# State-space layer on eight cores: the prefix output summed over positions instead of through a copied-out state

## The edit

The B tile is no longer transposed. Its eight chunks of columns (seven earlier ones and the own) are each multiplied with C of the own chunk, so the turn banks hold products of B and C, 128 earlier positions by 128 own positions for each chunk. These are split in a high and a low part, as B was. The sum for each pair of hidden tiles runs over the earlier positions with these as one side, and so gives the prefix part of y at once. The state, its copy by ScalarE and the product with C are gone; VectorE scales each pair out of the misc bank, in place of each half group. y_off has two slots, and some waits and aliases follow the new names.

```diff
 def mid_jobs(k):
-    jobs += [("state", p) for p in pair_at(k, 5) if p % 4 != 1]
+    jobs += [("past", p) for p in pair_at(k, 5) if p % 4 != 1]
...
 def end_jobs(k):
-    jobs += [("diag", h) for h in half_at(k, 4)] + [("state", p) for p in pair_at(k, 4) if p % 4 == 1]
-    jobs += [("c", g) for g in b_at(k, 0)] + [("off", h) for h in half_at(k, 5)]
+    jobs += [("diag", h) for h in half_at(k, 4)] + [("past", p) for p in pair_at(k, 4) if p % 4 == 1]
+    jobs += [("c", g) for g in b_at(k, 0)]
...
-LAST_JOBS = [("turn", N_TILES - 2), ("dec", 2 * H2), ("dec", 2 * H2 + 1), ("off", H1), ("state", PAIRS - 2), ("turn", N_TILES - 1),
-             ("gate", H2), ("yt", H1), ("state", PAIRS - 1), ("diag", H2), ("off", H2), ("out", H1), ("yt", H2), ("out", H2)]
+LAST_JOBS = [("turn", N_TILES - 2), ("dec", 2 * H2), ("dec", 2 * H2 + 1), ("past", PAIRS - 2), ("turn", N_TILES - 1),
+             ("gate", H2), ("yt", H1), ("past", PAIRS - 1), ("diag", H2), ("out", H1), ("yt", H2), ("out", H2)]
...
-            def state_out(p):
-                act.wait_ge(state_done, p + 1)
-                if p >= 2:
-                    act.wait_ge(off_done, p // 2)
-                nc.scalar.activation(state[:, p % 2 * 256:p % 2 * 256 + 256],
-                                     misc_bank[MISC_JOBS.index(("state", p)) % 2][:, 0:256], ACT.Copy).then_inc(state_ready, 1)
...
-            def from_state(h):
-                dve.wait_ge(off_done, h + 1)
+            def from_past(p):
+                h, part = p // 2, slice(p % 2 * 256, p % 2 * 256 + 256)
+                dve.wait_ge(past_done, p + 1)
                 dve.wait_ge(ecs_ready, 1)
-                if h:
-                    dve.wait_ge(ysum_ready, h)
-                by_head = ecs[:, h * HALF_HEADS:(h + 1) * HALF_HEADS].unsqueeze(2).to_broadcast([P, HALF_HEADS, HEAD_DIM])
-                src = misc_bank[MISC_JOBS.index(("off", h)) % 2]
-                nc.vector.tensor_tensor(y_off[:, :].rearrange("p (e d) -> p e d", e=HALF_HEADS),
-                                        src[:, :].rearrange("p (e d) -> p e d", e=HALF_HEADS), by_head, ALU.mult).then_inc(off_ready, 1)
+                if h >= 2:
+                    dve.wait_ge(ysum_ready, h - 1)
+                by_head = ecs[:, 4 * p:4 * p + 4].unsqueeze(2).to_broadcast([P, 4, HEAD_DIM])
+                src = misc_bank[MISC_JOBS.index(("past", p)) % 2]
+                nc.vector.tensor_tensor(y_off[:, h % 2, part].rearrange("p (e d) -> p e d", e=4),
+                                        src[:, 0:256].rearrange("p (e d) -> p e d", e=4), by_head, ALU.mult).then_inc(off_ready, 1)
...
             for k in range(N_TILES):
                 for h in half_at(k, 5):
                     within_chunk(h)
-                for h in half_at(k, 6):
-                    from_state(h)
...
                 if k == N_TILES - 1:
                     within_chunk(H1)
+                for p in pair_at(k, 5):
+                    from_past(p)
                 for h in yt_at(k, 1):
                     low_part(h)
                 if k:
                     taps(k)
...
-                for c in range(PRE if is_b(k) else CHUNKS):
-                    ins = nc.tensor.transpose(turn_bank[c // 4][:, c % 4 * P:c % 4 * P + P], src[:, c * P:c * P + P], ident[:, :])
                 if is_b(k):
+
                     pe.wait_ge(c_ready, g + 1)
-                    ins = nc.tensor.matmul(turn_bank[1][:, (PRE - 4) * P:], src[:, OWN:], c_feat[:, g % 2, :], start=True, stop=True)
+                    for c in range(CHUNKS):
+                        ins = nc.tensor.matmul(turn_bank[c // 4][:, c % 4 * P:c % 4 * P + P], src[:, c * P:c * P + P],
+                                               c_feat[:, g % 2, :], start=True, stop=True)
+                else:
+                    for c in range(CHUNKS):
+                        ins = nc.tensor.transpose(turn_bank[c // 4][:, c % 4 * P:c % 4 * P + P], src[:, c * P:c * P + P], ident[:, :])
                 ins.then_inc(turn_done, 1)
 
-            def prefix_state(p):
+            def from_prefix(p):
                 g = p // 4
-                dst = misc("state", p)
-                pe.wait_ge(blo_ready, g + 1)
+                dst = misc("past", p)
+                pe.wait_ge(sclo_ready, g + 1)
                 pe.wait_ge(hslo_ready, 2 * p + 2)
-                three_passes(dst[:, 0:2 * P], [lambda c: b_hi[:, g % 2, c, :], lambda c: b_lo[:, g % 2, c, :]],
-                             [lambda c: hs_hi[:, p % 2, c, :], lambda c: hs_lo[:, p % 2, c, :]], PRE).then_inc(state_done, 1)
+                three_passes(dst[:, 0:2 * P], [lambda c: sc_hi[:, g % 2, c, :], lambda c: sc_lo[:, g % 2, c, :]],
+                             [lambda c: hs_hi[:, p % 2, c, :], lambda c: hs_lo[:, p % 2, c, :]], PRE).then_inc(past_done, 1)
...
-            def from_state(h):
-                dst = misc("off", h)
-                pe.wait_ge(state_ready, 2 * h + 2)
-                nc.tensor.matmul(dst[:, :], c_feat[:, h // 2 % 2, :], state[:, :], start=True, stop=True).then_inc(off_done, 1)
```

More of the change, by code:

```diff
@@ L197, in build @@
         sums.close()
-        b_hi = sb("b_hi", [P, 2, PRE, STATE], F32R)
-        b_lo = sb("b_lo", [P, 2, PRE, STATE], F32R)
-        state = sb("state", [P, HALF_CH])
+        sc_hi = sb("sc_hi", [P, 2, PRE, P], F32R)
+        sc_lo = sb("sc_lo", [P, 2, PRE, P], F32R)
         cb = sb("cb", [P, 2, P])
@@ L203, in build @@
         d_row = sb("d_row", [P, HEADS])
-        y_off = sb("y_off", [P, 512])
+        y_off = sb("y_off", [P, 2, HALF_CH])
         gate = sb("gate", [P, 512])
@@ L227, in build @@
         a_row = cs_rest
-        x1_t = y_off
-        s_down_b = state[:, :]
+        x1_t = sq
+        s_down_b = y_off[:, H1 % 2, :]
         f_silu = decay[:, 0, :]
@@ L306, in build @@
         turn_done = sem("turn_done")
-        bhi_ready = sem("bhi_ready")
-        blo_ready = sem("blo_ready")
+        schi_ready = sem("schi_ready")
+        sclo_ready = sem("sclo_ready")
         cb_ready = sem("cb_ready")
@@ L312, in build @@
         hslo_ready = sem("hslo_ready")
-        state_done = sem("state_done")
-        state_ready = sem("state_ready")
+        past_done = sem("past_done")
         dec_done = sem("dec_done")
@@ L326, in build @@
         diag_ready = sem("diag_ready")
-        off_done = sem("off_done")
         off_ready = sem("off_ready")
@@ L382, in out_parts @@
                 return flat(w_hi[:, slot, :, :]), flat(w_lo[:, slot, :, :])
-            return flat(b_hi[:, (GROUPS - 2) % 2, 0:4, :]), flat(b_lo[:, (GROUPS - 2) % 2, 0:4, :])
+            return flat(sc_hi[:, (GROUPS - 2) % 2, 0:4, :]), flat(sc_lo[:, (GROUPS - 2) % 2, 0:4, :])
         def tap_col(g, ct, tap):
@@ L485, in _ @@
                 sp.dma_start(f_raw[:, i, :, :], w_ffn[i]).then_inc(f_loaded[i], 16)
-            sp.wait_ge(state_done, PAIRS)
+            sp.wait_ge(past_done, PAIRS)
             for i in range(F_IN_H, I_TILES):
                 sp.dma_start(f_raw[:, i, :, :], w_ffn[i]).then_inc(f_loaded[i], 16)
-            sp.wait_ge(off_done, HALVES)
+            sp.wait_ge(ysum_ready, H1 + 1)
             sp.dma_start(s_down_b, s_down.partition_broadcast(P)).then_inc(s_down_loaded, 16)
@@ L567, in hidden_lo @@
                 if p >= 2:
-                    pool.wait_ge(state_done, p - 1)
+                    pool.wait_ge(past_done, p - 1)
                 part = slice(m % 2 * P, m % 2 * P + P)
@@ L579, in gated @@
                 pool.wait_ge(diag_ready, h + 1)
-                pool.wait_ge(off_ready, h + 1)
+                pool.wait_ge(off_ready, 2 * h + 2)
                 yh = y[:, h % 2, :]
-                nc.gpsimd.tensor_tensor(yh, yh, y_off[:, :], ALU.add).then_inc(ysum_ready, 1)
+                nc.gpsimd.tensor_tensor(yh, yh, y_off[:, h % 2, :], ALU.add).then_inc(ysum_ready, 1)
                 pool.wait_ge(ysum_ready, h + 1)
@@ L724, in c_first_tap @@
                 if g >= 2:
-                    act.wait_ge(off_done, 2 * (g - 1))
+                    act.wait_ge(turn_done, (g - 2) * GROUP_TILES + 1)
                 src = misc_bank[MISC_JOBS.index(("c", g)) % 2]
@@ L732, in c_silu, with scores_high @@
                 nc.scalar.activation(c_feat[:, g % 2, :], c_feat[:, g % 2, :], ACT.Silu).then_inc(c_ready, 1)
-            def b_high(g):
+            def scores_high(g):
                 act.wait_ge(turn_done, g * GROUP_TILES + 1)
                 if g >= 2:
[L737 to L740, removed]
+                    act.wait_ge(past_done, 4 * (g - 1))
+                nc.scalar.activation(flat(sc_hi[:, g % 2, 0:4, :]), turn_bank[0][:, :], ACT.Copy)
+                nc.scalar.activation(flat(sc_hi[:, g % 2, 4:PRE, :]), turn_bank[1][:, 0:(PRE - 4) * P], ACT.Copy)\
+                  .then_inc(schi_ready, 1)
             def hidden_hi(m):
@@ L745, in hidden_hi @@
                 if p >= 2:
-                    act.wait_ge(state_done, p - 1)
+                    act.wait_ge(past_done, p - 1)
```

(44 more changed lines are left out.)

## The program it belongs to

```python
hBC = silu(causal_conv(hBC, conv_w, conv_b))      # hid, B and C
dt = softplus(dt + dt_bias)
hid_dt = hid * dt[..., None]
M = einsum('bcihn,bcjhn->bcijh', Ch, Bh) * L      # within the chunk
Y_diag = einsum('bcijh,bcjhp->bcihp', M, hc)
decay_states = exp(A_cs[..., -1:] - A_cs)
states = einsum('bclhn,bhcl,bclhp->bchpn', Bh, decay_states, hc)
prev_states = einsum('bhij,bjhpn->bihpn', decay_chunk, states_cat)[:, :-1]
Y_off = einsum('bclhn,bchpn,bhcl->bclhp', Ch, prev_states, exp(A_cs))
y = Y_diag + Y_off + D_res
yg = y * silu(gate)       # then a norm per group, out_proj, residual, layer norm
...                       # then a gated feed-forward part and a layer norm
```

## Baseline

| | before |
|---|---|
| median of 3 runs | 791.46 us |
| the three runs | 790.88, 791.46, 888.62 us |
| span of the profiled execution (the slowest core) | 790.3 us |
| spans of the 8 cores | 785.3 to 790.4 us |
| TensorE (PE) busy | 760.4 us, 96% |
| VectorE (DVE) busy | 537.3 us, 68% |
| ScalarE (ACT) busy | 476.8 us, 60% |
| GpSimd (POOL) busy | 456.3 us, 58% |
| TensorE from 40 to 670 us | busy 628.19 of 630 us, granted clock 1.00 |
| TensorE from 720 to 790 us | busy 55.15 of 70 us, granted clock 0.92 |

### One profiled run, no edit

How to read it: one execution, slowest core, us unless ns; L and a number is a source line. 1 busy time by engine, 2 the same in 40 slices (tenths; PEclk the granted TensorE clock), 3 DMA queues, 4 the chain that set the end, 5 groups by cost and what they waited for, 6 DMA issues and landing times.

```text
span 790.3 us, 12123 instructions; the slowest of 8 cores (785.3 to 790.4 us)
## 1 busy us (share of the span) xinstructions
PE 760.4 (96%) x4366; PEld 645.3 (82%) x4382; DVE 537.3 (68%) x769; ACT 476.8 (60%) x726; POOL 456.3 (58%) x331
## 2 busy tenths in 40 slices
PE   5999999999999999999999999999999999996896
PEld 5777888888888888888888888888888888785784
DVE  2798766676766877586847776686757776578533
ACT  4867567574848466565748565666658474746440
POOL 4543857585746666584838666484748565557300
PEclk9999999999999999999999999999999999999899
DMA  6402033223242114023232214213222323015920
GB/s 169 157 18 74 23 84 103 72 81 94 52 124 81 57 38 148 27 80 94 81 94 81 67 34 141 52 55 94 86 89 80 84 58 113 27 35 152 304 97 13
DMA packets 35002, 67.52 MB, mean 85 GB/s; under 512 B 5096, under 2 KB 5480, under 8 KB 34944
## 3 DMA queue, kind: packets, MB, share of 16 engines
q1 hardware_dynamic: 34944, 66.76, 28.6%
HBM read 66.38 MB, written 0.36 MB: 84 GB/s over the span
## 4 chain that ended last, share of the span: by engine, by line
PE 82%; DVE 7%; issue 6%; ACT 2%; DMA 2%; SPq 1%; POOL 0%; POOLq 0%; DVEq 0%; ACTq 0%
PE proj L1218 47%; PE misc L1218 15%; PE turn L1330 7%; PE misc L1360 4%; DVE conv L958 2%; PE misc L1382 2%; PE misc L1384 2%; PE misc L1383 2%; PE misc L1367 2%; DMA w_raw<-in_w 2%; DVE mix L1055 1%; PE misc L1373 1%; PE misc L1307 1%; PE misc L1351 1%; DVE e_t L948 0%
## 5 line engine op out<-in xcount | busy, mean ns | idle before, releaser
L958 DVE SCALAR_TENSOR_TENSOR conv<-proj,par,conv 128x1023 f32<-128x1023 f32 (+2 forms) x216 | 276.6, 1281 | 137.0 <-ACT conv L714 131.8
L1218 PE MATMUL proj<-h_hi,w_hi 128*128 128x512 f32 x584 | 243.0, 416 | 1.8 <-DVE h_lo L934 1.4
L1218 PE MATMUL proj<-h_hi,w_lo 128*128 128x512 f32 x584 | 230.7, 395 | 0.0
L1218 PE MATMUL proj<-h_lo,w_hi 128*128 128x512 f32 x584 | 230.6, 395 | 0.0
L541 POOL TENSOR_TENSOR w_lo<-w_raw,w_hi 128x512 fp32r<-128x512 f32 x72 | 94.6, 1314 | 215.6 <-ACT w_hi L665 215.5
L714 ACT ACTIVATE conv<-proj,par 128x1024 f32<-128x1024 f32 x72 | 86.9, 1206 | 108.0 <-PE proj L1218 108.0
L570 POOL TENSOR_TENSOR hs_lo<-hs_f,hs_hi 128x896 fp32r<-128x896 f32 x63 | 134.9, 2141 | 9.3 <-ACT hs_hi L748 8.6
L1218 PEld LDWEIGHTS proj<-h_hi,w_hi 128*128 128x128 f32 x584 | 109.7, 188 | 28.8 <-issue 4.2
L1218 PEld LDWEIGHTS proj<-h_hi,w_lo 128*128 128x128 f32 x584 | 109.6, 188 | 26.5
L1218 PEld LDWEIGHTS proj<-h_lo,w_hi 128*128 128x128 f32 x584 | 109.9, 188 | 25.0 <-issue 3.4
L720 ACT ACTIVATE conv<-conv 128x1024 f32<-128x1024 f32 x72 | 76.3, 1060 | 68.0 <-DVE conv L958 67.3
(11 more groups left out here) (181 smaller groups left out, 1138.3 us busy)
## 6 DMA issues: line engine op xcount, KB each, us to landing
w_raw<-in_w SPq DMA_DIRECT2D x72, 256.0 KB, 4.6
g_raw<-in_w SPq DMA_DIRECT2D x64, 256.0 KB, 4.2
wo_raw<-out_w SPq DMA_DIRECT2D x60, 256.0 KB, 2.8
f_raw<-w_ffn SPq DMA_DIRECT2D x11, 768.0 KB, 12.6
xs<-x SPq DMA_DIRECT2D x4, 512.0 KB, 7.9
w_c<-in_w SPq DMA_DIRECT2D x8, 256.0 KB, 4.5
w_raw<-out_w SPq DMA_DIRECT2D x4, 256.0 KB, 6.2
mix<-in_w SPq DMA_DIRECT2D x1, 256.0 KB, 10.8
```

The costliest lines, as they stand in the source:

```text
L958: nc.vector.scalar_tensor_tensor(dst[:, back:], src[:, 0:TOKENS - back], tap_col(g, ct, TAPS - 1 - back), dst[:, back:], ALU.mult, ALU.add)\
L1218: ins = nc.tensor.matmul(out_ap, lhs[a](i), rhs[b](i), start=j == 0, stop=j == len(products) - 1)
```

## A guess before measuring

The prediction took TensorE, busy 96% of the span, to set the time. From 791.5 us it took 7.5 us net of TensorE instructions and 1 us in the tail, giving 783 us, range 780 to 788.

## Measured

Run time went down by 0.8%.

| | before | changed |
|---|---|---|
| median | 792.12 us (20 runs) | 786.28 us (20 runs) |
| lowest | 790.88 us | 785.06 us |
| ratio to before, 95% interval | | 0.992 (0.9902 to 0.9937) |
| span of the profiled execution | 790.3 us | 784.1 us |
| TensorE busy | 760.4 us | 756.3 us |

What follows compares the result with a forecast made beforehand.

Steps and rivals of the forecast that it cites:

- TensorE is the limit, and the net count of its instructions is the gain: TensorE's stream: 13.8 us of products with the state removed, 6.3 us of products of B with C added, net 7.5 us less.
- In the tail the product with the state and the scaling behind it go from the series, for about 1 us: Behind the last tile: scaling of the last pair can run under the within-chunk products, so about 1 us more goes.
- A bank that VectorE frees late is unlikely to hold TensorE up, since half a projection of 2.8 us lies nearly always between the sum and the second next user: Misc banks freed by in-order VectorE: waits there could eat the gain, giving about 799 us, but were thought unlikely.
- 0.5 us at every one of the 32 banks: Misc banks: if TensorE waited this long at each, 16 us would eat the gain, giving about 799 us; thought unlikely.
- Other engines' work is off the path: ScalarE loses 32 copies; VectorE makes 32 scaling calls in place of 16, another few us of 790; neither sets the time.

## Review

### Why the forecast had the direction and the range right and the gain too large

The main cause of the measured 6 us is work taken from TensorE, which is busy for 628 of 630 us in the stage of the group tiles. In a kernel with the change that kept the transposes of B and left out the products of B and C for the seven earlier chunks, the last projection ended 11.96 us earlier than in the kernel before: that is the price of 14 products with the state. With the products of B and C in, it ended 5.42 us earlier: they take 6.54 us back. The main cause of the shortfall against the forecast 8.5 us is a new wait of 2.9 us on TensorE just behind the last projection; moving one instruction of VectorE ahead took it away and made the kernel 2.1 us faster.

- *TensorE is the limit, and the net count of its instructions is the gain.* Right for the stage, too large for the tail. 16 products at 0.86 us minus 56 added instructions at 0.11 us was to give 7.5 us. The prices measured 0.854 and 0.117 us. In the stage up to the last projection there are only 14 of the 16 products, so 5.4 us show there. Of the other two, one stood in the kernel before ahead of a wait of TensorE of 4.9 us for the last hidden tile, so its 0.86 us was time that TensorE would have waited. The saving of the other is part of the next step.
- *In the tail the product with the state and the scaling behind it go from the series, for about 1 us.* They did go, and the time from the last products within the chunk to the transposes of y fell from 6.2 to 4.7 us (medians of the 8 cores). But the step that was named is only a part of it. From the start of the addition of the within-chunk part to the end of the product with the gate, VectorE needed 4.10 us on six cores of the kernel before (4.9 and 5.1 us on the other two) and 2.14 to 2.5 us in the changed kernel. About 1.0 us of the fall is the removed part. Another 1.0 us was not forecast: before, the product with the gate took 1.65 us, while GpSimd split weights, and in the changed kernel 0.69 us, with GpSimd idle. On the slowest core of the kernel before:

```profile
739.43 1.65 DVE L1173 TENSOR_TENSOR y<-y,gate 128x512 f32<-128x512 f32 x1
```

In the changed kernel y is ready before TensorE has finished the output products of the half before, so some of the fall is lost again in waiting for TensorE's own stream:

```profile
733.62 0.48 PE L1368 MATMUL misc<-wo_hi,y_hi 128*128 128x512 f32 x1
733.84 0.69 DVE L1048 TENSOR_TENSOR y<-y,misc 128x512 f32<-128x512 f32 x1 [1.86 <-PE misc L1351]
...
734.56 0.69 DVE L1157 TENSOR_TENSOR y<-y,y_off 128x512 f32<-128x512 f32 x1
...
735.29 0.69 DVE L1160 TENSOR_TENSOR y<-y,gate 128x512 f32<-128x512 f32 x1
...
736.44 0.60 PE L1359 MATMUL misc<-ident,y 128*128 128x128 f32 x4
```

- *A bank that VectorE frees late is unlikely to hold TensorE up, since half a projection of 2.8 us lies nearly always between the sum and the second next user.* This is the step that failed. It holds for the whole stage, where no wait for y_off is recorded. Behind the last projection nothing of that length lies between: eight transposes and one decay product, about 1 us. There TensorE waited 2.9 us for a scaling of 0.41 us that stood in VectorE's queue behind the last tile's taps and a weighting. The forecast priced such waits only as 0.5 us at every one of the 32 banks, and not as one long one.
- *What that wait costs.* In the chain of waits of the changed kernel it leads on through the decay, the parts of the gate weights, the mix and the last hidden tile to the last pair's sum (start us, us, what):

```profile
709.67 1.15 DVE hs_f L1026 x2
...
711.21 0.34 DVE y_off L1058
711.60 0.40 PE misc L1342
...
713.04 1.15 ACT g_hi L761 x2
714.21 0.58 DVE g_lo L1142
...
716.66 3.49 DVE mix L1040 x2
720.15 2.50 DVE acc L1091
...
724.48 0.96 ACT hs_hi L745
725.46 1.10 DVE hs_lo L1149
...
726.70 4.82 PE misc L1205 x21
```

With that one scaling moved between the second and third tap of the last tile, and nothing else, the kernel took 784.17 us in place of 786.24, and the end in its profile came 2.8 us earlier. With the wait alone put into the kernel before, that kernel was slower by a ratio of 1.0029 (1.0007 to 1.0052), about 2.3 us, and on the two cores that kept a mean clock of 0.99 in its profile the last pair's sum and the end came 2.1 us later. So the wait cost 2 to 3 us, which is the size of the gap between the forecast and the result. A second new wait, of up to 2.0 us, was taken away alone and the end did not move (726.44 against 726.64 us).

- *The agreement of the remaining terms is in part luck.* The product that lay off the path was counted 0.86 us too high, and the shorter product with the gate gave 1.0 us that nobody had counted. In the profiles 1.4 us more of the gain go with a lower clock on half of the cores of the kernel before, behind the transposes of y; how much of the measured 6 us that is stays open.
- *Other engines' work is off the path.* Right for the amount: ScalarE's busy time fell by 9.9 us, and VectorE's 32 scalings cost 13.3 us where the 16 had cost 10.9. It was the place of one scaling in the order that mattered.

On such queues the Trainium skill's page "Perfetto Trace Analysis", section "Matmuls", says that independent groups of matmuls should rotate through different PSUM banks so that the emptying of one overlaps the next. Here the rotation has two banks, and the trace agrees as far as there is other work between: no wait for such a bank in the 630 us of the loop, and 2.9 us at the first place without it.

### What to carry to other kernels

When the emptying of a rotating buffer moves to another engine that works in order, look for the place where the time between producer and next user is shortest, usually behind the last iteration of the loop, and place the read there by hand. An average over the loop (628 of 630 us busy) says nothing of it. Price a removed product and an added one by the distance from start to start in the trace, and count how many of each lie in the stage that is full, and price those outside it by what waits behind them. Both prices were within 7% here, and a wait of 3 us was the larger error.

### What the runs showed of the hardware

On five of the eight cores of the changed kernel the clock fell behind the new wait. On one of them TensorE had idled for about 2.9 us, and then the matmuls of the next sum came 0.21 us apart, later 0.12 us; from 712.5 to 715.4 us the granted clock was 0.50:

```profile
712.47 0.41 PE L1205 MATMUL misc<-hs_lo,sc_hi 128*128 128x256 f32 x1
712.69 0.41 PE L1205 MATMUL misc<-hs_hi,sc_lo 128*128 128x256 f32 x1
...
715.60 0.28 PE L1205 MATMUL misc<-hs_lo,sc_hi 128*128 128x256 f32 x1
715.72 0.28 PE L1205 MATMUL misc<-hs_hi,sc_lo 128*128 128x256 f32 x1
```

The distance nearly doubled at the half clock, 1.2 in place of 2.4 GHz. The Trainium skill's page "TensorE: Matmul & The Clock Gate", section "What's actually happening", names these two states. The trace agrees here. The sum took 3.9 to 4.0 us from its first start to its last on these five cores and 2.4 us on the three where the clock stayed up behind the same wait. It did not set what came next: the last pair's sum began at 672.5 to 672.8 us from the first turn on all eight.

In the profile of the kernel with the scaling between the taps, two cores ran the feed-forward part at a granted clock of 0.81, which is neither of these two. This is a window on one of them (length, busy us of TensorE, its weight loads, VectorE, ScalarE and GpSimd, clock, DMA share, GB/s):

```profile
745.00:780.00 35.00, 34.71 (x195) 27.46 (x194) 7.45 (x22) 10.27 (x23) 0.00 (x0) 0.81 0.11 45
```

From 745 to 770 us TensorE was busy throughout on this core and on one with a clock of 1.00; the first has 148 matmul records there, the second 168. The two cores at 0.81 had spans of 785.7 and 786.0 us and the others 777.4 to 781.8. An effect of 2 us is therefore read better from the stages of each core than from the slowest core alone.

An instruction of VectorE with two operands in SBUF can take much longer beside GpSimd. In the kernel before the same kind of addition to acc took 2.58 us while GpSimd split parts, and 0.75 us with GpSimd idle:

```profile
722.95 2.58 DVE L1105 SCALAR_TENSOR_TENSOR acc<-out_half,cols,acc 128x512 f32<-128x512 f32 x1
...
749.81 0.75 DVE L1105 SCALAR_TENSOR_TENSOR acc<-out_half,cols,acc 128x512 f32<-128x512 f32 x1 [0.66 <-POOL cols L591]
```

The Trainium skill's page "SBUF — State Buffer", section "SBUF: two separate sides", says that such an instruction and a GpSimd instruction that reads SBUF need the same pair of ports, and that one of them blocks until the other is through; the two durations agree with that. It is not always VectorE that gets the worse of it: on six cores of the kernel before the last sum of y took 0.69 us beside a split by GpSimd, and on one of them that split took 1.83 us where the one ahead of it had taken 1.29; on the other two cores the sum took 1.5 and 1.7 us. The 2.58 us lie on the chain that leads to the last pair in both kernels; whether moving them would help was not tried.
